# VectorE: low part of the mix result ahead of the vertex sum in each frame step

### What is the reference?

```python
def _layer(x, A, W, b, g, be, m, v, relu):
    x = jnp.einsum('btvc,co->btvo', x, W)
    x = jnp.einsum('uv,btvo->btuo', A, x)
    x = x + b
    x = (x - m) * (g * jax.lax.rsqrt(v + EPS)) + be
    if relu:
        x = jax.nn.relu(x)
    return x
x = _layer(x, A, W0, b0, g0, be0, m0, v0, relu=True)
x = _layer(x, A, W1, b1, g1, be1, m1, v1, relu=True)
x = _layer(x, A, W2, b2, g2, be2, m2, v2, relu=False)
return x.mean(axis=2)
```

### What does the change do?

In each frame step VectorE's two subtractions for the mix of step s+3 are issued before the vertex sum of step s, where they had been issued after it. The relu of layer 0 stays ahead of both, and the parts of gx and the blocks' operations stay behind both. No operation is added, dropped or resized. The function is used by the loop's body as well as by the unrolled steps. In the last three steps, which have no later mix, the order is as before.

```diff
                         weigh_last(at + s, s % 2)
-                    vertex_sum(at + s, s % 2, col)
                     if not steps or s + 3 < steps:
                         g_low_part(at + s + 3, (s + 3) % 2)
+                    vertex_sum(at + s, s % 2, col)
                     if s % STEPS == 0 and not (steps and s + STEPS > steps):
                         gx_left_parts(i + s // STEPS + 1)
                     if steps:
                         beside(s)
```

### What does the profiler show before the change?

One profiled execution on the slowest core, in us unless ns is written; L12 is line 12 of the kernel. 1 busy time (PEld: TensorE's weight loads), 2 busy tenths in 40 slices (PEclk: granted clock), 3 DMA queues, 4 the chain that ended last, 5 costly groups with the idle time before them and its releaser, 6 DMA issues.

```text
span 870.2 us, 17248 instructions
## 1 busy us (share of the span) xinstructions
PE 830.2 (95%) x6592; PEld 780.0 (90%) x6592; DVE 660.9 (76%) x1125; ACT 572.6 (66%) x944; POOL 481.1 (55%) x721
## 2 busy tenths in 40 slices
PE   4999999999999999999989999999989999999987
PEld 2999999998899998899889999899989998898886
DVE  5578778779878777878797787787877877776565
ACT  2567767786767777776767667777777767654633
POOL 3365565566956575457655575466755745454132
PEclk9999999999999999999999999999999999999999
DMA  3300000100101001001010010000100100000000
GB/s 103 138 13 22 15 7 22 22 9 15 21 3 23 18 7 24 11 13 24 1 23 12 12 23 8 17 17 7 23 11 14 23 1 14 1 4 4 8 4 10
DMA packets 25294, 16.21 MB, mean 19 GB/s; under 512 B 22290, under 2 KB 23940, under 8 KB 24970
## 3 DMA queue, kind: packets, MB, share of 16 engines
q1 hardware_dynamic: 25226, 15.29, 7.1%
HBM read 11.91 MB, written 3.38 MB: 18 GB/s over the span
## 4 chain that ended last, share of the span: by engine, by line
PE 81%; DVE 10%; ACT 4%; POOL 2%; issue 2%; DMA 1%; SPq 0%; POOLq 0%; DVEq 0%
PE ps L492 38%; PE ps L478 8%; PE ps L501 7%; PE ps L503 7%; PE ps L502 7%; PE ps L852 3%; PE ps L835 2%; PE ps L836 1%; DVE buf_r L1321 1%; DVE buf L1346 1%; PE ps L467 1%; POOL buf L1107 1%; PE ps L615 1%; PE ps L636 1%; PE ps L667 1%
## 5 line engine op out<-in xcount | busy, mean ns | idle before, releaser
L1107 POOL TENSOR_TENSOR buf<-buf,mean_a 128x300 f32<-128x300 f32 x510 | 382.7, 779 | 302.5 <-ACT buf L897 296.5
L492 PE MATMUL ps<-gcn_sb,buf 113*128 113x150 f32 x2736 | 392.3, 295 | 5.5 <-DVE buf_r L1321 4.7
L492 PEld LDWEIGHTS ps<-gcn_sb,buf 113*128 113x128 f32 x2736 | 362.4, 191 | 7.1 <-DVE buf_r L1321 5.8
L887 ACT ACTIVATE buf_r<-ps 128x450 fp32r<-128x450 f32 x342 | 186.1, 547 | 120.8 <-PE ps L492 120.8
L1321 DVE TENSOR_TENSOR buf_r<-ps,buf_r 128x450 fp32r<-128x450 f32 x342 | 210.2, 624 | 53.0 <-ACT buf_r L887 51.7
L897 ACT ACTIVATE buf<-ps,c,bn_t 128x900 f32<-128x900 f32 x171 | 188.4, 1101 | 85.0 <-PE ps L503 84.7
L1326 DVE TENSOR_SCALAR buf<-ps 113x512 f32<-113x512 f32 x171 | 117.8, 689 | 97.2 <-PE ps L478 95.8
L1346 DVE TENSOR_REDUCE buf<-buf 128x12 f32<-128x900 f32 (+1 forms) x171 | 184.7, 1080 | 7.7 <-POOL buf L1107 7.6
L501 PE MATMUL ps<-buf_r,w1g_h 128*128 128x450 f32 x342 | 142.8, 418 | 0.7 <-ACT buf L897 0.7
L503 PE MATMUL ps<-buf_r,w1g_l 128*128 128x450 f32 x342 | 125.4, 367 | 0.0
L502 PE MATMUL ps<-buf_r,w1g_h 128*128 128x450 f32 x342 | 125.1, 366 | 0.0
(11 more groups left out here) (178 smaller groups left out, 648.3 us busy)
## 6 DMA issues: line engine op xcount, KB each, us to landing
gx_rows<-gx_parts SPq DMA_DIRECT2D x22, 126.6 KB, 3.7
buf_g<-gx_rows SPq DMA_DIRECT2D x43, 63.3 KB
moe_sb<-moe SPq DMA_DIRECT2D x1, 2064.0 KB, 12.3
x_tile<-x SPq DMA_DIRECT2D x22, 84.4 KB, 3.6
buf_g<-gx_rows SPq DMA_DIRECT2D x43, 42.2 KB
tail_sb<-tail SPq DMA_DIRECT2D x1, 1269.5 KB, 7.7
buf_g<-gx_rows SPq DMA_DIRECT2D x43, 21.1 KB
gcn_sb<-gcn SPq DMA_DIRECT2D x1, 586.0 KB, 4.0
```

Source lines behind the costliest of these rows:

```text
L492: mm = pe.matmul(g_ps[:, v, at:at + 2 * V], h1[:, par, b, :], g("mix", BR)[:, b % 2 * 2 * V:(b % 2 + 1) * 2 * V], start=(k == 0), stop=(k ...
L887: act.activation(gh[:, par, v * HALF:(v + 1) * HALF], g_ps[:, v, :], ACT.Copy).then_inc(g_high, 1)
L1107: a = pool.tensor_tensor(split(h2w[:, par, :], SF)[:, cols, :], split(h2[:, par, :], SF)[:, cols, :], mean_a[:].rearrange("p (a v) -> p a ...
```

### What were the times without the change?

| | |
|---|---|
| median of 3 runs | 871.44 us |
| profiled execution, its own time | 872.3 us |
| its span | 870.2 us |
| TensorE matmul busy | 830.2 us (95%) |
| VectorE busy | 660.9 us (76%) |
| ScalarE busy | 572.6 us (66%) |
| GpSimd busy | 481.1 us (55%) |
| granted TensorE clock, mean | 0.991 |
| share of the chain that ended last | TensorE 81%, VectorE 10%, ScalarE 4%, GpSimd 2% |

### What did the forecast say?

TensorE, 95% busy, was taken to bound the frame steps, with 4.7 us of waits as ceiling. About 2 us off, less 0.5 to 1 us, gave net about 1 us off 871.44: 870.2 us, range 865.5 to 874.0 us.

### Did it help?

The edit cost 0.89% of the run time.

The changed kernel takes 880.06 us (median of 5 runs, 878.07 to 880.58) against 871.44 us: 8.6 us more, ratio 1.0089 (95% interval 1.0068 to 1.0111). The profiled execution took 878.07 us with a span of 876.2 us.

What follows compares the result with a forecast made beforehand.

Steps and rivals of the forecast that it cites:

- the low part of the mix would be freed from GpSimd: Low part no longer behind the vertex sum's 7.6 us of waits for weighing: about 2 of TensorE's 4.7 us off.
- the vertex sum filled an idle gap before: Ordinary step: the 1.08 us sum lies where ScalarE makes the high part; low part cannot start earlier, the gap becomes idle.
- in crowded steps the order is only rotated: Where blocks' operations crowd VectorE: same operations between low parts, so after an on-time one the next comes as before.
- the pushed relu has a whole step of slack: Ordinary step: the sum moves into 0.47 us of idle before the next relu, pushing it some 0.6 us, harmlessly.
- the blocks' operations starting 1.08 us later: VectorE's block operations start up to 1.08 us later; with GpSimd's later buffer, 0.5 to 1 us allowed as loss.
- clock dips: Strongest faster case: all eight waits go with TensorE's idle clock dips, 4.7 plus about 2 us, 865 us; over 0.5% faster: 0.22.
- GpSimd gets its buffer back later: GpSimd's product buffer is returned later; counted with the later block operations in the 0.5 to 1 us loss.

### Why was the prediction wrong?

The prediction said 870.2 us, almost no change; the kernel took 880.06 us.

**The main cause.** With the vertex sum moved behind the low part of the mix, VectorE's operations on SBUF (the parts of gx, and some of the blocks' operations) fell into the time in which GpSimd weighs, and those that have two SBUF inputs or cast ran about twice as long beside it. VectorE's busy time rose by 14.0 us, from 660.9 to 674.9 us. The relu of layer 0 behind them came late, and TensorE's waits for it rose from 1.6 to 7.6 us. What shows it: with VectorE's order left as changed, and GpSimd made to weigh only after the parts of gx, VectorE was busy for 662.7 us and the kernel took 874.29 us, which is 5.8 of the 8.6 us lost; with the parts of gx moved ahead of the sum it took 875.08 us, 5.0 us less than the changed kernel.

**The second cause is the order itself.** One blocks' operation, the tokens' low part, now stands behind the vertex sum of 1.08 us, and TensorE waited 2.1 us for it instead of 0.9 us. Right behind that wait the granted clock was 0.50 for over 3 us, where it had been 1.00. The two frame steps there took 12.08 us instead of 9.22 us. With GpSimd made to weigh only after the parts of gx and the blocks' operations they still took 11.88 us; with those operations moved ahead of the vertex sum they took 9.22 us.

**That the low part of the mix would be freed from GpSimd: right in kind, not in size.** The vertex sum's waits for GpSimd fell from 7.6 to 1.7 us. TensorE's waits of 4.7 us for the low part, of which the prediction let about 2 us go, left the list altogether. Which share of them the wait for GpSimd had made, no run tells apart, and in the changed kernel the waits for the relu took more than their place.

**That the vertex sum filled an idle gap before, and that idle time would now stand there: right.** VectorE's idle time ahead of the low part rose from 51.7 to 119.5 us, and that ahead of the relu fell from 95.8 to 28.8 us.

**That in crowded steps the order is only rotated, with the same operations between one low part and the next, so that the next comes when it did before: this is the step that failed.** It took each operation's duration as fixed. The vertex sum is a reduction with one SBUF input and ran in 1080 ns beside GpSimd or not. In the old order 154 of the 171 sums lay beside a weighing and kept that time free of others; in the new order only 36 did, and of the 22 casts for the parts of gx 16 lay there instead of 1. What took its place does not bear the company: the cast of the parts of gx went from 295 to 614 ns, the subtraction from 442 to 777 ns, one centring operation of the blocks from 424 to 816 ns.

**That the pushed relu has a whole step of slack: it holds for the ordinary step it was read from, not for the crowded ones.** In a step with the parts of gx and blocks' operations TensorE waited 1.7 us for it. How much such a delay costs was measured in the old order: 14.2 us of VectorE time that reads one SBUF input, put behind the parts of gx, cost 4.3 us (875.77 us), near the 5.0 to 5.8 us that sparing the parts of gx gave back.

**That the blocks' operations starting 1.08 us later, together with GpSimd's later buffer, cost 0.5 to 1 us: too small.** The wait for the tokens' low part alone grew by 1.2 us, and with the lower clock behind it the two frame steps there took 2.9 us longer, still 2.7 us with the weighing held back. The prediction counted clock dips only on the side of a gain.

**That GpSimd gets its buffer back later: true, and no loss is seen from it.** Its waits for the vertex sum rose from 5.4 to 56.4 us. In the kernel with the parts of gx and the blocks' operations ahead of the sum they were 165.3 us, and that kernel was the fastest, at 866.48 us.

What stays open: with GpSimd held back for the parts of gx and the blocks' operations the kernel took 868.63 us, 2.1 us less than the kernel before (ratio 0.9973, interval 0.9953 to 0.9993). The kernel before has overlaps of its own, as its VectorE was busy 9.2 us longer than that kernel's (651.7 us). So the 2.1 us are not the worth of the order alone, and how much of the changed kernel's loss the slower blocks' operations made is not parted from what they had cost before. The profiled execution of the changed kernel took 878.07 us at a granted clock of 0.990; three others took 880.06 to 880.58 us at 0.987, so the trace does not hold all of the median's loss.

### What carries over to other kernels?

When an operation is moved on VectorE, ask what then lies beside GpSimd, not only what lies ahead of what: a reduction, or an operation that reads PSUM, keeps its time there, and one that reads two SBUF tiles or casts may double. In the trace, compare the mean of each operation and the engine's busy time before and after; in this kernel a busy time that grew with an unchanged list of operations pointed to another engine. An allowance for an operation that comes later has to look at each place where TensorE waits for it: one such wait, 1.2 us longer, cost 2.9 us with the lower clock behind it. Where GpSimd has slack, hold it back with a wait until the sensitive operations are done, or put them ahead of the operation that releases GpSimd: done for all of them, either made this kernel faster than it had been at first (868.63 and 866.48 us).

### What did the runs show of the hardware?

- Beside three weighing operations on GpSimd in a row, VectorE was let in between two of them: in one step the cast for the parts of gx began 0.11 us after the weighing did, and took 0.78 us instead of 0.27 us, the length of one weighing operation (779 ns on average in the trace before); the subtraction behind it took 0.84 us instead of 0.39 us. The cast was done 0.9 us after the weighing began, which lasted 2.41 us. The Trainium skill ("SBUF — State Buffer", section "Who interferes with whom") describes this as an exclusive hold for the whole instruction, with the later of the two blocked; these lengths fit that, though spans on GpSimd are rough.
- GpSimd lost little by it: the mean of its weighing operations was 779 ns before and 789 ns after, while VectorE's busy time grew by 14.0 us.
- An operation with one PSUM and one SBUF input of 128x256 took 0.41 us within the weighing, and 0.41 us in the kernel in which the weighing began only after it; the low part of the mix, with such inputs of 128x450, never took more than 630 ns in the trace before.
- Behind a wait of TensorE of 1.9 to 2.1 us for the tokens' low part the granted clock was 0.50 for over 3 us in the four traces that have this wait; in the three in which the same wait was 0.9 us it stayed at 1.00 there.
